# Four value jobs moved into the preparation, and the tokens normalised by ScalarE

**Profiler page.** One profiled execution on the slowest core, in us unless ns is written; L12 is line 12 of the kernel. 1 busy time (PEld: TensorE's weight loads), 2 busy tenths in 40 slices (PEclk: granted clock), 3 DMA queues, 4 the chain that ended last, 5 costly groups with the idle time before them and its releaser, 6 DMA issues.

```text
span 551.2 us, 9777 instructions; the slowest of 8 cores (548.5 to 551.2 us)
## 1 busy us (share of the span) xinstructions
PE 526.2 (95%) x3608; PEld 425.3 (77%) x3608; DVE 378.0 (69%) x672; ACT 297.5 (54%) x577; POOL 291.6 (53%) x228
## 2 busy tenths in 40 slices
PE   1599999999999999999999999999999999999997
PEld 1488787878878787787777988787878878776697
DVE  5895747757577574775955475579767676788874
ACT  1456545464464654646455557565565646565631
POOL 5331564646546465464868002846656565767600
PEclk9999999999999999999999999999999999999998
DMA  7513303022030220402211010321202144420000
GB/s 216 153 42 93 76 1 94 4 64 61 11 78 20 59 66 11 94 4 68 58 41 49 1 49 12 89 54 50 66 26 64 26 141 126 117 61 11 1 2 19
DMA packets 22556, 31.40 MB, mean 57 GB/s; under 512 B 3437, under 2 KB 15982, under 8 KB 22510
## 3 DMA queue, kind: packets, MB, share of 16 engines
q1 hardware_dynamic: 22510, 30.79, 21.6%
HBM read 15.53 MB, written 0.26 MB: 29 GB/s over the span
## 4 chain that ended last, share of the span: by engine, by line
PE 89%; DVE 7%; DMA 1%; ACT 1%; issue 1%; SPq 0%; DVEq 0%; ACTq 0%
PE attn_out L843 19%; PE work L909 13%; PE work L923 11%; PE scores L823 11%; PE max_scores L860 10%; PE scores L829 9%; DVE part_max L1201 3%; PE work L961 2%; PE scores L923 2%; PE work L935 2%; PE max_scores L1030 2%; PE work L953 1%; DMA v_sb<-x 1%; PE max_scores L868 1%; PE scores L1011 1%; DVE v_sb L1182 1%
## 5 line engine op out<-in xcount | busy, mean ns | idle before, releaser
L796 POOL TENSOR_TENSOR sums<-sums,probs 128x512 f32<-128x512 f32 (+1 forms) x194 | 252.7, 1303 | 102.1 <-ACT probs L1056 93.2
L1056 ACT ACTIVATE probs<-scores 128x512 f32<-128x512 f32 (+1 forms) x232 | 133.6, 598 | 90.6 <-PE scores L829 73.6
L1201 DVE TENSOR_REDUCE part_max<-max_scores 128x1 f32<-128x512 f32 (+2 forms) x256 | 147.0, 627 | 28.2 <-PE max_scores L860 26.2
L823 PE MATMUL scores<-q_hi,k_both 128*128 128x256 f32 (+1 forms) x464 | 129.2, 302 | 0.4 <-ACT probs L1056 0.4
L829 PE MATMUL scores<-q_lo,k_one 65*128 65x256 f32 (+1 forms) x464 | 120.4, 283 | 0.0
L1258 DVE TENSOR_TENSOR k_both<-work,k_both 64x512 fp32r<-64x512 f32 (+2 forms) x122 | 76.6, 628 | 51.7 <-ACT k_both L1110 50.2
L823 PEld LDWEIGHTS scores<-q_hi,k_both 128*128 128x128 f32 (+1 forms) x464 | 87.0, 188 | 24.5 <-issue 19.2
L843 PE MATMUL attn_out<-probs,v_sb 128*64 128x256 f32 x824 | 104.1, 387 | 0.0
L829 PEld LDWEIGHTS scores<-q_lo,k_one 65*128 65x128 f32 (+1 forms) x464 | 87.3, 188 | 2.2
L1110 ACT CAST k_both<-work 64x512 fp32r<-64x512 f32 (+2 forms) x122 | 64.9, 532 | 30.4 <-PE work L909 29.1
L843 PEld LDWEIGHTS attn_out<-probs,v_sb 128*64 128x64 f32 x824 | 53.6, 136 | 34.4 <-issue 8.1
(11 more groups left out here) (162 smaller groups left out, 710.6 us busy)
## 6 DMA issues: line engine op xcount, KB each, us to landing
k_one<-k_both SPq DMA_DIRECT2D x64, 128.0 KB, 2.3
k_one<-k_both SPq DMA_DIRECT2D x48, 100.0 KB, 2.2
v_sb<-x SPq DMA_DIRECT2D x4, 512.0 KB, 7.4
w_v<-wv SPq DMA_DIRECT2D x8, 256.0 KB, 2.6
w_q<-wqk SPq DMA_DIRECT2D x16, 128.0 KB, 2.4
w_k_raw<-wqk SPq DMA_DIRECT2D x16, 128.0 KB, 2.4
w_o<-wo SPq DMA_DIRECT2D x16, 128.0 KB, 2.0
v_sb<-wp SPq DMA_DIRECT2D x4, 512.0 KB, 5.5
```

The source lines that it names most:

```text
L796: nc.gpsimd.tensor_tensor(acc, probs[0:rows, (g - 1) % RING, :] if t == 1 else acc, probs[0:rows, g % RING, :], ALU.add).then_inc(sums_add ...
L823: nc.tensor.matmul(dst, k_both[b][a][:, cut], q_hi[b][a][:, :], start=True, stop=False)
L1056: nc.scalar.activation(probs[0:m, g % RING, :], score_banks[g % 2][0:m, :], ACT.Exp, scale=SCALE).then_inc(probs_ready, 1)
L1201: nc.vector.tensor_reduce(part_max[:, a * Q_TILES + i, j:j + 1], max_banks[n % 3][:, 0:width], AX.X, ALU.max).then_inc(max_taken, 1)
```

**Timings so far.**

| what | us |
|---|---|
| time, median of 3 runs (552.73 to 553.47) | 553.42 |
| the profiled execution, its own time | 553.56 |
| its span, slowest core (cores 548.5 to 551.2) | 551.2 |
| TensorE busy | 526.2 (95%) |
| VectorE busy | 378.0 (69%) |
| ScalarE busy | 297.5 (54%) |
| GpSimd busy | 291.6 (53%) |
| share of TensorE in the chain that ended last | 89% |

**Computes.**

```python
def _attn(xq, xc, Wq, Wk, Wv, Wo, bo):
    q, k, v = xq @ Wq, xc @ Wk, xc @ Wv          # 16 heads of 64
    scores = einsum('bnhd,bshd->bhns', q, k) * 64 ** -0.5
    return einsum('bhns,bshd->bnhd', softmax(scores), v).reshape(B, N, 1024) @ Wo + bo
x = _attn(_ln(x, g1, b1), _ln(x, g1, b1), Wq1, Wk1, Wv1, Wo1, bo1) + x
x = _attn(_ln(x, g2, b2), context, Wq2, Wk2, Wv2, Wo2, bo2) + x
x = _geglu_ff(_ln(x, g3, b3), Wp, bp, Wf, bf) + x      # a * gelu(gate) @ Wf + bf
```

**Change tried.** Eight value jobs of the second quarter stood in units 0 and 1, four in each. Four of them (0 to 3) now stand at the end of the preparation, and units 0 and 1 keep two each. All four groups of tokens are normalised by ScalarE, as scale times x plus minus mean times scale in place; VectorE makes the reciprocal and the product for a group. ScalarE also makes the high parts of the first key and value weights. All three lists of the preparation and the places of unit 0 are new. A job `root` on ScalarE uses the square root once ahead of the first statistics. Transposes of the identity into a free bank (`keep_clock`, now the job `warm`) are new in the preparation: 20, 8, 8 and 6 of them; the 15, 14 and 9 at the end were there before. Small hunks with declarations and adjusted semaphore counts are left out.

```diff
--- before.py
+++ after.py
@@ -40,6 +40,7 @@
 K_CHUNKS = 4
 DIRECT_TILES = 3
 LATE = 6
+SCALAR_GROUPS = (0, 1, 2, 3)
 
 
 class Layer:
@@ -103,8 +104,8 @@
 
 
 VALUES = {
-    0: ((1, 0), (1, 1), (1, 2), (1, 3)),
-    1: ((1, 4), (1, 5), (1, 6), (1, 7)),
+    0: ((1, 4), (1, 5)),
+    1: ((1, 6), (1, 7)),
     2: ((2, 0), (2, 1), (2, 2), (2, 3)),
     3: ((2, 4), (2, 5), (2, 6), (2, 7)),
     4: ((3, 0), (3, 1), (3, 2), (3, 3)),
@@ -119,25 +120,27 @@
 
 WEIGHTS = {2: 2, 4: 3, 6: 4, 7: 5, 9: 7}
 
+WARM = (20, 8, 8, 6, 15, 14, 9)
+
 PLACES = {}
 for _u in (0,):
     PLACES[_u] = (
         "q k0",
         "pv",
-        "v0 m0 k1",
+        "k1",
+        "m0 v0 pv",
         "m1",
-        "qk k2",
-        "k3 m2",
-        "lk pv",
-        "m3 v1",
-        "m4 pv",
-        "m5",
-        "pv m6",
+        "m2 k2 m3",
+        "qk",
+        "v1",
+        "k3 m4",
+        "pv m5",
+        "",
+        "lk v2 m6",
         "m7",
         "",
-        "wk v2 row",
-        "pv",
-        "v3",
+        "row wk pv v3",
+        "",
     )
 for _u in (1, 2, 3, 4, 5, 6,):
     PLACES[_u] = (
@@ -293,16 +296,17 @@
 
 BETWEEN = {
     "start": (
-        "turn.0.0 load_wv.1 turn.0.1 turn.1.0 q turn.1.1 turn.2.0 split.0.0 k.0 split.0.1 turn.2.1 "
-        "split.1.0 split.1.1 turn.3.0 turn.3.1 split.2.0 split.2.1 split.3.0 m.0 load_k.1 k.1 m.1 v.0.0 "
-        "k.2 m.2 v.0.1 m.3 v.0.2 k.3 m.4 v.0.3 split.3.1 m.5 v.0.4 m.6 m.7 load_q.2 v.0.5 row load_wv.2 "
-        "v.0.6 load_bias.1 v.0.7",
-        "token_stats.0 token_stats.1 token_norm.0 token_stats.2 token_norm.1 split.0.0 token_stats.3 "
-        "token_norm.2 split.0.1 wk.0 wv.0 token_norm.3 split.1.0 split.1.1 q k.0 split.2.0 m.0 split.2.1 "
-        "m.1 k.1 split.3.0 split.3.1 m.2 k.2 m.3 bias.0 m.4 k.3 m.5 m.6 m.7 wv.1 wk.1",
-        "token_stats.0 token_stats.1 turn.0.0 token_stats.2 turn.0.1 turn.1.0 q token_stats.3 turn.1.1 "
-        "turn.2.0 k.0 turn.2.1 turn.3.0 k.1 v.0.0 turn.3.1 k.2 v.0.1 v.0.2 k.3 v.0.3 v.0.4 table.0 v.0.5 "
-        "row v.0.6 v.0.7",
+        "warm.0 turn.0.0 turn.0.1 turn.1.0 warm.1 split.0.0 q load_wv.1 warm.2 turn.1.1 k.0 warm.3 "
+        "turn.2.0 split.0.1 turn.2.1 split.1.0 split.1.1 k.1 m.0 v.0.0 split.2.0 m.1 turn.3.0 split.2.1 "
+        "load_q.2 v.0.1 turn.3.1 m.2 k.2 m.3 v.0.2 load_bias.1 v.0.3 k.3 m.4 v.0.4 split.3.0 m.5 v.0.5 "
+        "v.0.6 m.6 v.0.7 m.7 v.1.0 v.1.1 load_k.1 row load_wv.2 v.1.2 split.3.1 v.1.3",
+        "token_stats.0 token_norm.0 token_stats.1 token_norm.1 token_stats.2 split.0.0 token_norm.2 "
+        "split.0.1 token_stats.3 split.1.0 wk.0 q token_norm.3 split.1.1 k.0 wv.0 m.0 split.2.0 k.1 "
+        "split.2.1 m.1 split.3.0 m.2 split.3.1 m.3 bias.0 k.2 m.4 k.3 m.5 wv.1 m.6 m.7 wk.1",
+        "root.0 token_stats.0 token_norm.0 token_stats.1 token_norm.1 turn.0.0 token_stats.2 turn.0.1 "
+        "turn.1.0 wk.0 token_norm.2 q wv.0 token_stats.3 turn.1.1 k.0 token_norm.3 turn.2.0 k.1 turn.2.1 "
+        "v.0.0 turn.3.0 v.0.1 turn.3.1 k.2 k.3 v.0.2 v.0.3 v.0.4 table.0 v.0.5 v.0.6 v.0.7 v.1.0 row "
+        "v.1.1 v.1.2 v.1.3",
     ),
     "change": (
         "sum pv v.4.0 yt.0 v.4.1 yt.1 v.4.2 v.4.3 v.4.4 v.4.5 lt.1.0 v.4.6 lt.1.1 v.5.0 q load_wv.7 v.5.1 "
@@ -313,7 +317,7 @@
         "table.1 v.5.3 v.5.4 v.5.5 row v.5.6 v.6.0 v.6.1 v.6.2",
     ),
     "end": (
-        "pv sum yt.0 yt.1 lt.2.0 lt.2.1",
+        "pv sum warm.4 yt.0 yt.1 warm.5 lt.2.0 warm.6 lt.2.1",
         "rn.0 rn.1 yt.0 stats.2.0 yt.1 norm.2.0 stats.2.1 norm.2.1 lt.2.0 lt.2.1 bias.2",
         "out std.2.0 std.2.1 lt.2.0 lt.2.1 table.2",
     ),
...
@@ -499,7 +508,8 @@
             return stack.enter_context(nc.semaphore(name))
 
         x_own = sb("x_own", [P, Q_TILES, DIM])
-        preloaded = sb("preloaded", [P, 1])
+        minus_mean = sb("minus_mean", [P, TOKEN_TILES])
+        preloaded = sb("preloaded", [P, 2])
         xq_t = sb("xq_t", [P, DIM_TILES, QUERIES])
         xn_hi = sb("xn_hi", [P, DIM_TILES, TOKENS], FP32R)
         token_memory = ExitStack()
...
@@ -869,12 +881,6 @@
 
             def work_job(job, unit_tiles):
                 kind, work = job[0], work_of(job)
-                if job == ("yt", UNITS - 1, 0):
-                    keep_clock(15)
-                elif job == ("lt", 2, 0):
-                    keep_clock(14)
-                elif job == ("lt", 2, 1):
-                    keep_clock(9)
 
                 if uses[job] > 1:
                     pe.wait_ge(taken(job), uses[job] - 1)
@@ -882,7 +888,10 @@
                     pe.wait_ge(probs_ready, unit_tiles)
                 if kind == "turn":
                     _, g, c = job
-                    pe.wait_ge(normalised, 4 * g + 4)
+                    if g in SCALAR_GROUPS:
+                        pe.wait_ge(scalar_normalised, 4 * SCALAR_GROUPS.index(g) + 4)
+                    else:
+                        pe.wait_ge(normalised, 4 * (g + 1 - sum(k < g for k in SCALAR_GROUPS)))
                     for j in range(4):
                         last = nc.tensor.transpose(work[:, j * P:(j + 1) * P],
                                                    x_stage[:, 4 * g + j, c * P:(c + 1) * P], ident[:, :])
@@ -914,7 +923,7 @@
                     layer = 2 * Q // QUARTERS
                     if n == 0:
                         pe.wait_ge(wv_ready, Q + 1)
-                    if Q == 0:
+                    if Q <= 1:
                         pe.wait_ge(xn_lo_ready, 2 * (n // 2) + 2)
                     terms = projection(layer)
                     for t in range(2 * n, min(2 * n + 2, LAYERS[layer].steps)):
...
@@ -984,6 +993,8 @@
                 for job in step.jobs:
                     if job[0] == "max":
                         max_pair(job)
+                    elif job[0] == "warm":
+                        keep_clock(WARM[job[1]])
                     elif job[0] in WORK:
                         work_job(job, tiles)
                     elif job[0] == "pv":
@@ -1058,8 +1069,27 @@
 
             def job_part(job):
                 kind = job[0]
+                if kind == "root":
+                    nc.scalar.activation(preloaded[:, 1:2], eps_col[:, :], ACT.Sqrt)
+                    return
                 if kind == "table":
-                    nc.scalar.activation(preloaded[:, :], eps_col[:, :], (ACT.Exp, ACT.Exp, ACT.Gelu)[job[1]])
+                    nc.scalar.activation(preloaded[:, 0:1], eps_col[:, :], (ACT.Exp, ACT.Exp, ACT.Gelu)[job[1]])
+                    return
+                if kind == "token_norm":
+                    g = job[1]
+                    act.wait_ge(minus_mean_done, SCALAR_GROUPS.index(g) + 1)
+                    for t in range(4 * g, 4 * g + 4):
+                        nc.scalar.activation(x_stage[:, t, :], x_stage[:, t, :], ACT.Identity,
+                                             bias=minus_mean[:, t:t + 1], scale=rstd[:, t:t + 1]
+                                             ).then_inc(scalar_normalised, 1)
+                    return
+                if kind == "wk":
+                    act.wait_ge(k_loaded, 16)
+                    nc.scalar.copy(w_k_hi[:, :, :], w_k_raw[:, :, :]).then_inc(wk_hi_ready, 1)
+                    return
+                if kind == "wv":
+                    act.wait_ge(wv_loaded, 16)
+                    nc.scalar.copy(w_v_parts[0][:, 0:2, :], w_v[:, :, :]).then_inc(wv_hi_ready, 1)
                     return
                 if kind == "token_stats":
                     act.wait_ge(moments_done, 4 * job[1] + 4)
@@ -1148,7 +1178,7 @@
                         exp(*step.tile)
                     elif job[0] == "out":
                         copy_out(job[1])
-                    else:
+                    elif job[0] not in ("wk", "wv") or step.tile is None:
                         job_part(job)
                 if step.copy_out is not None:
                     copy_out(step.copy_out)
@@ -1206,10 +1236,20 @@
                                                 ALU.max).then_inc(query_max_ready, 1)
                 elif kind == "wk":
                     T = job[1]
+                    if T == 0:
+                        dve.wait_ge(wk_hi_ready, 1)
+                        nc.vector.tensor_tensor(w_k_lo[:, :, :], w_k_raw[:, :, :], w_k_hi[:, :, :].bitcast(FP32),
+                                                ALU.subtract).then_inc(wk_ready, 1)
+                        return
                     dve.wait_ge(k_loaded, 16 * (T + 1))
                     split(w_k_raw[:, :, :], w_k_hi[:, :, :], w_k_lo[:, :, :], wk_hi_ready, wk_ready, T)
                 elif kind == "wv":
                     Q = job[1]
+                    if Q == 0:
+                        dve.wait_ge(wv_hi_ready, 1)
+                        nc.vector.tensor_tensor(w_v_parts[0][:, 2:4, :], w_v[:, :, :],
+                                                w_v_parts[0][:, 0:2, :].bitcast(FP32), ALU.subtract).then_inc(wv_ready, 1)
+                        return
```

(19 more changed lines are left out.)

**After the run.** The kernel now needs 0.64% less time.

The changed kernel takes 549.90 us (median of 4 runs, 549.34 to 550.05) where the kernel before, beside it, takes 553.44 us. The ratio is 0.9936, 95% interval 0.9925 to 0.9948: faster by 3.5 us. In four of the six experiments, and beside them, some executions were disturbed on the chip and are left out of every time given here; of the first experiment this leaves two of four, 554.18 and 554.88 us.

A forecast was written before the change was run, and what follows sets the result against it. TensorE was taken to bound the kernel where the change acts. From 553.4 us, 5.7 us less in units 0 and 1 and 0.4 us more in the preparation gave 548.0 us, between 545.8 and 551.5.

The forecast's parts named there:

- The direction and the place: Whole kernel: faster, with chance 0.88, by value jobs leaving units 0 and 1, where TensorE has no slack.
- The price of a value job in the units: Units 0 and 1: each job removed holds the chain for 1.43 us, so four give 5.7 us.
- The preparation: Up to the first scores: four jobs add 5.7 us, an earlier dense part offsets them, 0.4 us is left.
- the earlier start: Preparation: the first maximum matmul, at 27.69 us before, moves about 5 us forward.
- ScalarE's price: Preparation: 16 normalisations at about 0.37 us each on ScalarE, some 6 us, for which it has room.
- The query copy: Early preparation: by following the new order with known durations, it ends near 19 us.
- the first key split: Early preparation, ahead of the first maximum matmul: by the new order it ends near 23 us.
- The stretch from the first maxima to the first scores: Late preparation: 25 us of matmuls and about 1 us of stalls, first scores at 48 to 49 us.
- What the jobs do in the preparation: End of the preparation: the four jobs add 5.7 us and fill no hole; an earlier dense part must close it.
- The fillers: Preparation: the added idle transposes are short and mostly in waits; no cost of their own in the sum.
- The rival: Preparation: ScalarE holds back query and key copies, jobs cost 5.7 us, fillers 1.5 us; 555 us; chance of slower 0.05.

The follow-up runs named there:

- the first experiment: The changed kernel with only the four moved value jobs put back into units 0 and 1: 554.18 and 554.88 us.

**Why the prediction was right in direction, and where its sum missed.**

**What made the kernel faster.** The time fell from 553.4 to 549.9 us. Units 0 and 1 each lost two value jobs and became 4.8 us shorter together, while the preparation, which took on the four jobs (5.8 us of matmuls), became only 2.3 us longer (first scores from 47.4 to 49.7 us, median of the cores). It became no longer than that because the new preparation has a hole of 3.6 us for them: after its last maximum matmuls TensorE has nothing to do until VectorE has reduced them. With the jobs put back into the units, the new preparation ended at 48.8 us, and at 47.4 us with that wait filled by idle transposes; both kernels lost the gain (554.2 to 554.9, and 552.8 us). With two of the four jobs put back the time lay between, at 550.7 us. The hole opens because TensorE gets to its dense part earlier while VectorE's last step of the maxima does not come earlier: it came at 44.0 us before, and at 44.0 us in the new preparation with the jobs taken out. The earlier start needs ScalarE: with VectorE normalising in the same order, the maxima ended 3.5 us later and the time was 553.9 us. The jobs moved to the end of the old preparation gave 554.9 us.

**What this does not show.** 1.1 us of the 3.6 is VectorE's split of the second quarter's value weights. Before, it stood behind VectorE's last maxima; now it stands ahead of them, as the moved jobs need it. It kept that place in the two kernels with the jobs put back. With it behind the maxima again, the new preparation without the jobs would end some 1.1 us earlier, and the kernel take near 551.7 us for 552.8 (an estimate from VectorE's timeline, not tried). So the normalisation on ScalarE may well be worth about 1 us by itself; by the same estimate moving the jobs is worth 1.8 us on top of it.

**The direction and the place: right.** TensorE was said to have no slack in units 0 and 1 and many holes in the first 30 us of the preparation, and the gain was to come from the units. It did.

**The price of a value job in the units: mis-sized.** Four times 1.43 us made 5.7 us; the runs gave 4.8. Unit 0 lost 2.32 us and unit 1 2.47, for 2.86 each. A job of 1.43 us is matmul time, but it also stood where others needed time. TensorE's timeline late in unit 0 of the changed kernel:

```profile
76.34 0.27 PE L948 MATMUL work<-ident,query_max 128*4 128x128 f32 x1 [0.61 <-DVE query_max L1235]
76.54 2.38 PE L855 MATMUL attn_out<-probs,v_sb 128*64 128x256 f32 x20
```

A value job stood ahead of this transpose before; now TensorE stands still 0.61 us for VectorE's maxima. It is the new places in unit 0 that took the job away from there: with all four jobs at the new places the wait was there too (0.64 us), and unit 0 took 36.42 us where it had taken 35.88, which is the 0.54 us that is missing; the two jobs fewer then gave their full 2.86. With the old places kept and two jobs taken out, the same wait came up (0.63 us), and unit 0 gave back only 2.09 us. In unit 1 some 0.3 of the missing 0.4 us are a wait as well: its first transposes of the context began 0.41 us after the start of the matmul ahead of them, for 0.12 before, as VectorE's reciprocal of the sums released their bank 0.3 us too late, on all eight cores.

**The preparation: off by 1.9 us in the median of the cores (0.4 forecast, 2.3 measured).** The mis-sized term is the earlier start. The maxima were to begin 5 us earlier and began 2.7 us earlier (27.69 to 25.02 us; 2.1 us in the median of the cores). ScalarE's price was taken from a copy of 256 columns on 64 partitions, 0.37 us; a normalised tile took 0.52 us, 2.07 for a group. The query copy ended at 19.9 us where "near 19" was said, the first key split at 24.1 where "near 23" was said, and the maxima then stood behind the second keys, which had waited 0.9 us for GpSimd's low part. Following four engines' orders by hand gave a chain that was too short by a wait of this kind. Part of the miss is no fault of the chain: VectorE's statistics of the second group of tokens, for which it had mostly waited for the load, began at 7.5 us before and at 8.2 us in the changed kernel (medians of the cores); counted from there, the maxima begin 3.0 us earlier. The stretch from the first maxima to the first scores was put at 26 us with its stalls and took 25.1, which gave 0.9 us back.

**What the jobs do in the preparation: wrong in its mechanism, without cost to the sum.** The jobs "fill no hole by themselves", it said, as they come last, and the earlier start was to make up for them. But TensorE is not what bounds the end of the new preparation once they are taken out: it waits 3.6 us for VectorE, as one product of maxima costs TensorE 0.24 us and VectorE 0.64. The earlier start alone, with that wait filled, brought the first scores nothing (47.4 us, as before); it opened the hole, and the jobs fill it. The sum came out near because a stretch in which TensorE is full all through adds up the same either way.

**The fillers: right as priced.** They were called short and mostly in waits. Without them the first scores came 0.27 us later, and the kernel took 550.6 us, not clearly more than 549.9. The early load of the square root's table was not priced and not tried alone.

**The rival.** It said that ScalarE, with all it had to do, would hold back the copies, so that the jobs would cost their full 5.7 us and the time would be 555 us. ScalarE was busy 17.4 of 20 us in the early window, but the maxima still began earlier.

**The total.** The forecast of 548.0 us lay 1.9 us under the measured 549.9. By the slowest cores, the units miss 0.9 us (4.8 for 5.7) and the preparation 1.35 us (1.75 for 0.4; the slowest core of before had its second load 1.2 us later than the median core, that of the changed kernel 0.7 us later), less 0.9 us gained behind unit 1, where nothing was changed: 1.4 us. Most of the other half microsecond is between the two profiled spans, which fell by 3.9 us, and the medians of the times, which fell by 3.5. The 0.9 us behind unit 1 are luck of the comparison: on that core of before the granted clock read 0.81 from 537 us to the end, as in other kernels here, the changed one without fillers among them; what sets it off is open. The median core gained 2.6 us.

**What to carry to other kernels.**

When an engine seems full in a stretch, ask which chain it runs beside: here TensorE was full beside VectorE's maxima, so starting TensorE's part earlier brought nothing by itself (552.8 us for 553.0), and neither did moving work there alone (554.9 us for 553.6); both together made the kernel faster by 3.5 us. Price two moves of one change together and apart, and when one is taken back, take back with it what was reordered only for its sake: here a split of weights was not, which blurs what the first move is worth. When work is taken out of a full stretch, expect less than its duration, as it also covered waits of its neighbours; here 4.8 of 5.7 us came back.

**What the runs showed of the hardware.**

**Two short waits cost TensorE its clock.** In the kernel with the jobs put back, TensorE waited 1.29 us and, one matmul later, 1.59 us; the granted clock of the next 4.44 us was 0.62 on average (0.50, its level of 1.2 GHz, for 2 us of them, and 1.00, that of 2.4 GHz, at the end), and two value jobs took 4.44 us for 2.94 with the waits filled. A single wait of 1.44 us in the kernel with two of the jobs put back left it at 1.00. The Trainium skill, on the page "TensorE: Matmul & The Clock Gate", section "What's actually happening", has a clock gate in front of the array that is set by how busy it has been recently. The traces agree: the stretch that was kept busy with transposes kept 1.00, the one with two waits did not.

**The granted clock of the start is not to be trusted.** On the slowest core of the changed kernel it reads 1.00 in the first 20 us, and yet 20 transposes took 4.53 us, 0.23 each, where 8 later ones took 1.04, 0.13 each:

```profile
1.54 4.53 PE L880 MATMUL max_scores<-ident 128*128 128x128 f32 x20 [1.54 <-POOL ident L775]
...
18.23 1.04 PE L880 MATMUL max_scores<-ident 128*128 128x128 f32 x8
```

On core 2 of the same execution it reads 0.50 from 10 to 18 us, and the 8 transposes there took 1.92 us, for 1.91 on the core that reads 1.00. So both started slowly, and only one of the two records shows it.

**A subtraction on GpSimd holds up a copy on VectorE.** In the changed kernel a copy of 256 columns took VectorE 1.35 us, its twin a moment before 0.29, when GpSimd had begun a subtraction just ahead of it (VectorE's timeline, then GpSimd's):

```profile
14.17 0.29 DVE L1357 COPY xq_t<-probs 128x256 f32<-128x256 f32 x1 [1.21 <-ACT probs L1128]
...
15.02 1.35 DVE L1357 COPY xq_t<-probs 128x256 f32<-128x256 f32 x1
```

```profile
14.95 1.27 POOL L792 TENSOR_TENSOR xn_lo<-probs,xn_hi 128x512 fp32r<-128x512 f32 x1 [6.04 <-DVE xn_hi L1358]
```

The copy ends at 16.37, just behind the subtraction at 16.22, as if it had stood and waited rather than run slower. It lies on the chain that ended last, and costs 1.06 us ahead of the queries. Not every instruction is held up: the statistics of a group that began at 16.63, beside the next subtraction, took 1.39 us, as they do elsewhere (1.40). The Trainium skill, on the page "SBUF — State Buffer", section "Who interferes with whom", says that whoever issues first gets the shared pair of ports for the whole instruction; this trace agrees, and so does the kernel in which VectorE normalises, where a group that began 0.04 us ahead of such a subtraction took 2.41 us for 1.38.
